# A lookup in a loop's last round replaced by a gather, with a branch on three engines

## The chip, the cores and the metric

The kernel runs on one core of a Trainium2 chip. The metric is the device time of one execution in microseconds (us); of several runs the median is given.

## The reference, cut to what matters

A recommendation model (DLRM). For each of 2048 samples, one row of 128 numbers is taken from each of 26 tables; together with the sample's dense row that makes 27 vectors. All 351 products of two of them, and the dense row, go through three dense layers.

```python
e = jnp.stack([tbl_0[ids[:, 0]], tbl_1[ids[:, 1]], ..., tbl_25[ids[:, 25]]], axis=1)   # 2048 x 26 x 128
sd = jnp.einsum('bfd,bd->bf', e, r_dense_features)
ss = jnp.einsum('bfd,bgd->bfg', e, e)
z = jnp.concatenate([r_dense_features, sd, ss[:, iu, ju]], axis=1)      # iu, ju: the pairs f < g
h = jnp.concatenate([z, r_dense_features], axis=1)
h = jnp.maximum(h @ W_top1 + b_top1, 0.0)      # to 512
h = jnp.maximum(h @ W_top2 + b_top2, 0.0)      # to 256
y = h @ W_top3                                 # to 1
```

Six tables have 1000 rows, eleven 1250, eight 12500 and one 125000.

## The kernel before, in words

**Tiles and pairs.** The 2048 samples are 16 tiles of 128; two tiles (q = 0 and q = 1) are a pair, so there are pairs 0 to 7. `FINAL` will be the name of pair 7.

**Two ways to a table's rows.** For 17 tables GpSimd issues one indirect DMA per tile and table (L341, "gather"), which brings 128 rows into `rows`. TensorE transposes them against an identity, in five groups of up to four vectors ("turn" 0 to 4, L666), into one of three PSUM banks `psT`; ScalarE copies each group into `emb` (L412). The other nine tables, the smallest (`PICKED`, numbers k = 0 to 8), are held in SBUF, each as two parts `high` and `low` that add up to it. VectorE builds a one-hot matrix for a table and both tiles of a pair (`mark`, L547, `hot`, three buffers in turn), and TensorE multiplies each part with it (`look`, L647), once per 125 rows: 8 or 10 products for each part. ScalarE copies the result for tile 0 into `emb` (L402) and that for tile 1 into `side` (L403), from where one copy per pair puts all nine in their places (`place`, L428). A lookup serves the next pair: the round of pair p looks up for pair p + 1.

**Products and layers.** `products` (L696) makes the pair products of 128 samples in two banks of 64 matmuls. VectorE turns them (`turn_gram`, L573) and packs them (L581), TensorE transposes the features (L709), ScalarE copies them (L442), and layers 1 to 3 follow (L719, L728, L741, L749), with ScalarE's activations in between (L452, L460) and a copy and a store of the result (L468, L470).

**Order.** The order on every engine is written out by hand; engines meet by semaphores. On TensorE, pair 0 is written out, pairs 1 to 6 are six rounds of a hardware loop (L796, counter `pair`), and pair 7 is written out behind it. Each `step(pair, q)` has its tile's turns with other work laid between (`STAGES`; lookups only in steps of q = 1), then the features and layer 1 of the tile before, and its own products. ScalarE has pairs 2 to 6 as rounds of a loop, VectorE pairs 1 to 6. On GpSimd and SyncE nothing is a loop: the list of DMAs stands written out. In the second half of pair 7 the stages are `LAST_STAGES`.

**Extra gathers.** Pair 0 takes two of the nine tables (7 and 8, `EXTRA`) by gather as well, into `extra`, because their SBUF copies are loaded later.

A transfer that GpSimd issues waits for the transposes that last read the buffer (`transposed`, L337). A turn on TensorE waits for its gathers and for the copy that empties its bank.

Of the kernel before, what the change touches and what calls it, by code (L numbers as in the profile page):

```python
# [40 lines left out]
NP = 9  # L41
# [29 lines left out]
HOTS = 3  # L71
# [53 lines left out]
def build(nc, dense, ids, picks, tables, w1_pairs, w1_dense, b1, w2, b2, w3, out):  # L125
    with ExitStack() as ctx:
# [55 lines left out]

        h1_whole = [psH1[:, m, :] for m in range(M1)]
# [43 lines left out]

        def is_pair(pair, n):

            return isinstance(pair, int) and pair == n  # L230
# [10 lines left out]
        def previous(pair, x, looks):  # L241


            if is_pair(pair, 0):
                history = [((1, "look", g), -1, FIRST_BANK[kind, g]) if kind == "look" else
                           ((0, kind, g), 0, FIRST_BANK[kind, g]) for kind, g in FIRST]
                if looks:
                    history += [((1, kind, g), 0, SECOND_BANK[kind, g]) for kind, g in SECOND]
            else:
                history = [(y, pair - 1, BANK[y]) for y in PASSAGE]  # L250
                history += [(y, pair, BANK[y]) for y in PASSAGE if looks or y[1] == "turn"]

            at = max(n for n, (y, _, _) in enumerate(history) if y == x)
            for y, which, bank in reversed(history[:at]):
                if bank == history[at][2]:
                    return moved(which, y)
            return None
# [13 lines left out]
        def _(sp):  # L271
# [39 lines left out]
            for pair in range(1, PAIRS_OF_TILES):  # L311
# [5 lines left out]
                if pair < PAIRS_OF_TILES - 1:  # L317
                    for k in range(HOTS, NP):
                        load_picks(pair + 1, k)

        @block.gpsimd
        def _(pool):
# [23 lines left out]
            def gather_extra(q):  # L346

                for n, k in enumerate(EXTRA):
                    f = PICKED[k]
                    pool.indirect_dma_start(  # L350
                        out=extra[:, q, n, :], out_offset=None, in_=tables[f],
                        in_offset=bass.IndirectOffsetOnAxis(ap=idx[:, q, f:f + 1], axis=0),
                    ).then_inc(extra_gathered[q], 16)
# [3 lines left out]
            gather_extra(0)  # L357
            pool.wait_ge(rest_ids_loaded, 16)
            gather(0, 1)
            gather_extra(1)  # L360
            for pair in range(1, PAIRS_OF_TILES):
                gather(pair, 0)
                gather(pair, 1)

        @block.scalar
        def _(act):
# [10 lines left out]
            def move_extra(q):  # L377
# [3 lines left out]
                else:  # L381
# [5 lines left out]
                                   *((look_moved, len(EXTRA)) if q == 0 else (extra_moved, 1)))  # L387

# [32 lines left out]
            def place(pair, fresh):  # L421

                act.wait_ge(look_moved, NP * pair + NP)
# [3 lines left out]
                n = NP - len(EXTRA) if fresh else NP  # L427
# [3 lines left out]
            def fill(pair, q, stage, fresh, looks):  # L431
                for kind, g in stage:
                    if kind == "turn":
                        move_turn(pair, q, g, fresh)
                    elif looks:
# [36 lines left out]
            def step(pair, q, looks):  # L472
# [5 lines left out]
                fill(pair, q, STAGES[q][2], False, looks)  # L478
                take_features(*before(pair, q))
# [41 lines left out]
            fill(final, 1, LAST_STAGES[0], False, False)  # L521
            hidden2(final - 1, 1)
# [16 lines left out]
        def _(dve):  # L539
# [76 lines left out]
            def step(pair, looks):  # L616
# [5 lines left out]
                if looks:  # L622
                    for k in range(HOTS, NP):
                        mark(pair + 1, k, False)
                turn_gram(pair, 1)
# [6 lines left out]
        def _(pe):  # L632
# [25 lines left out]

            def turn(pair, q, g):
# [9 lines left out]
            def pass_on(pair, q, stage, looks):  # L669
                for kind, g in stage:  # L670
                    x = (q, kind, g)
                    if (kind == "turn" or looks) and previous(pair, x, looks) is not None:
# [7 lines left out]
            def products(pair, q, bank):  # L680

                if bank == 0:

                    pe.wait_ge(*moved(pair, (q, "turn", NG - 1)))
                    if q == 0:
                        pe.wait_ge(look_moved, NP * pair + NP)
# [66 lines left out]
            def step(pair, q, looks):  # L753
# [6 lines left out]
                pass_on(pair, q, STAGES[q][2], looks)  # L760
                layer1_dense(*before(pair, q))
# [40 lines left out]
            pass_on(final, 1, LAST_STAGES[0], False)  # L802
            layer2(final - 1, 1)
            pass_on(final, 1, LAST_STAGES[1], False)
# [55 lines left out]
```

## Time and profile before

| what | value |
|---|---|
| median of 3 runs | 377.02 us (376.61 to 377.12) |
| the profiled execution's own time | 375.77 us |
| its span | 374.0 us |
| PE busy | 345.2 us (92%) |
| PE weight loads busy | 322.1 us (86%) |
| DVE busy | 232.8 us (62%) |
| ACT busy | 153.7 us (41%) |
| POOL busy | 262.1 us (70%) |
| granted TensorE clock | full in all slices |

PE is TensorE, PEld its weight loads, DVE VectorE, ACT ScalarE, POOL GpSimd, SP SyncE. The span runs from the first to the last instruction; the execution's own time is 1.77 us longer. Busy time of a matmul overlaps that of its neighbours, and the time between two instructions' starts is the better measure of what one costs. "issue" as a releaser means that the profile shows nothing the engine waited for.

### The profile page before, as it was taken

The numbers are of one execution on the slowest core, as the hardware profiler recorded it, in microseconds if no ns is written. First come the engines' busy times: TensorE is split into PE (matmuls) and PEld (weight loads), VectorE is DVE, ScalarE is ACT, GpSimd is POOL, SyncE is SP. The second block draws the span as 40 slices with busy tenths as digits, with TensorE's granted clock in tenths as the row PEclk, the third lists the DMA queues.
The fourth block names the chain that finished last, engine by engine and source line by source line (L and its number), as shares of the span: only waits on it lengthen the run. The fifth ranks groups of instructions, "written<-read, shape, count | busy, mean of one in ns | idle before, by whom it ended". The sixth has DMA issues, their size and how long they took to land.

```text
span 374.0 us, 14838 instructions
## 1 busy us (share of the span) xinstructions
PE 345.2 (92%) x6476; PEld 322.1 (86%) x6476; DVE 232.8 (62%) x134; ACT 153.7 (41%) x393; POOL 262.1 (70%) x284
## 2 busy tenths in 40 slices
PE   1877997899999999999999999999999999999977
PEld 1766897789998899989998899988999899988875
DVE  4796998187925788087861879247980878612330
ACT  1688272236324443245322363244431554223723
POOL 6777777777777777777777777777777777777100
PEclk9999999999999999999999999999999999999999
DMA  6993479222322233223231323222232212121000
GB/s 164 261 230 83 121 190 253 60 76 75 76 68 63 71 77 70 64 61 80 70 78 49 77 65 81 65 62 71 71 74 61 61 56 56 49 56 53 24 4 2
DMA packets 23798, 31.10 MB, mean 83 GB/s; under 512 B 6706, under 2 KB 17858, under 8 KB 23772
## 3 DMA queue, kind: packets, MB, share of 16 engines
q0 software_dynamic: 8832, 18.11, 18.9%
q1 hardware_dynamic: 14908, 12.62, 13.6%
q8 instruction: 19, 0.31, 0.3%
q14 instruction: 7, 0.06, 0.0%
q10 hardware_dynamic: 32, 0.01, 0.0%
HBM read 30.70 MB, written 0.01 MB: 82 GB/s over the span
## 4 chain that ended last, share of the span: by engine, by line
PE 82%; DVE 9%; issue 5%; ACT 2%; DMA 1%; SPq 0%; ACTq 0%; DVEq 0%
PE psT L647 34%; PE psG L696 13%; PE psM L728 12%; PE psT L666 8%; PE psM L741 7%; DVE hot L547 6%; PE psM L719 3%; DVE low L562 2%; PE psM L749 2%; DMA raw<-tbl 1%; PE psM L709 1%; ACT emb L412 0%; PE psT L728 0%; DVE gram L573 0%; ACT h L452 0%
## 5 line engine op out<-in xcount | busy, mean ns | idle before, releaser
L341 POOL DMA_INDIRECT rows<-tbl,idx x272 | 257.4, 946 | 83.8 <-issue 80.8
L547 DVE TENSOR_TENSOR hot<-ids_here,psR 125x2048 fp32r<-125x2048 int16 (+1 forms) x70 | 169.4, 2451 | 17.0 <-PE psT L647 12.4
L573 DVE STREAM_TRANSPOSE gram<-psG 128x864 f32<-128x864 f32 (+1 forms) x32 | 43.4, 1441 | 110.6 <-PE psG L696 110.6
L647 PE MATMUL psT<-hot,high 125*128 125x256 f32 x596 | 86.8, 289 | 6.6 <-DVE low L562 4.6
L647 PEld LDWEIGHTS psT<-hot,high 125*128 125x128 f32 x596 | 75.7, 189 | 9.7 <-issue 4.9
L647 PE MATMUL psT<-hot,low 125*128 125x256 f32 x596 | 82.7, 282 | 0.0
L647 PEld LDWEIGHTS psT<-hot,low 125*128 125x128 f32 x596 | 76.1, 188 | 0.0
L402 ACT COPY emb<-psT 128x128 f32<-128x128 f32 x70 | 28.5, 407 | 97.2 <-PE psT L647 91.9
L696 PE MATMUL psG<-emb 128*27 128x27 f32 x4096 | 54.7, 193 | 7.9 <-issue 3.1
L696 PEld LDWEIGHTS psG<-emb 128*27 128x27 f32 x4096 | 45.0, 104 | 18.4 <-issue 13.2
L412 ACT COPY emb<-psT 128x512 f32<-128x512 f32 (+1 forms) x80 | 43.6, 557 | 18.2 <-PE psT L666 18.2
L728 PE MATMUL psM<-feat,w1p 117*128 117x128 f32 x372 | 46.2, 280 | 0.1
L666 PE MATMUL psT<-ident,rows 128*128 128x128 f32 x288 | 43.1, 275 | 3.0 <-DMA rows<-tbl,idx 1.5
L728 PEld LDWEIGHTS psM<-feat,w1p 117*128 117x128 f32 x372 | 42.9, 192 | 1.3 <-ACT feat L442 0.6
L452 ACT ACTIVATE h<-psM,b1s 128x128 f32<-128x128 f32 x62 | 17.8, 368 | 62.6 <-PE psM L728 62.6
L666 PEld LDWEIGHTS psT<-ident,rows 128*128 128x128 f32 x288 | 32.6, 141 | 5.9 <-issue 4.1
L741 PE MATMUL psM<-h,w2s 128*128 128x128 f32 x256 | 31.8, 276 | 0.7 <-issue 0.7
L741 PEld LDWEIGHTS psM<-h,w2s 128*128 128x128 f32 x256 | 30.0, 192 | 1.0 <-issue 0.7
L403 ACT COPY side<-psT 128x128 f32<-128x128 f32 x70 | 23.3, 333 | 0.0
L428 ACT COPY emb<-side 128x1152 f32<-128x1152 f32 (+1 forms) x8 | 19.3, 2416 | 0.0
L460 ACT ACTIVATE h<-psM,b2s 128x128 f32<-128x128 f32 x32 | 10.1, 366 | 19.2 <-PE psM L741 19.2
L719 PE MATMUL psM<-xT,w1x 128*128 128x128 f32 x124 | 16.4, 275 | 0.0
(38 smaller groups left out, 124.4 us busy)
## 6 DMA issues: line engine op xcount, KB each, us to landing
ids_here<-picks SPq DMA_DIRECT2D x70, 64.0 KB, 3.0
rows<-tbl,idx POOLq DMA_INDIRECT x272, 3.1
raw<-tbl SPq DMA_DIRECT2D x6, 448.0 KB
raw<-tbl SPq DMA_DIRECT2D x3, 560.0 KB
rows<-dense SPq DMA_DIRECT2D x16, 64.0 KB
w1p<-w_pairs SPq DMA_DIRECT2D x1, 702.0 KB
gram<-w_dense SPq DMA_DIRECT2D x1, 512.0 KB, 10.2
w2s<-w SPq DMA_DIRECT2D x1, 512.0 KB
```

What stands on the lines that cost most here:

```text
L341: pool.indirect_dma_start(out=rows[q][:, s, :], out_offset=None, in_=tables[f], in_offset=bass.IndirectOffsetOnAxis(ap=idx[:, tile, f:f + ...
L402: nc.scalar.copy(emb[0][:, :, NR + g], bank[:, 0, :])
L403: nc.scalar.copy(side[:, g, :], bank[:, 1, :]).then_inc(look_moved, 1)
L412: last = nc.scalar.copy(emb[q][:, :, slots[0]:slots[-1] + 1], bank[:, 0:len(slots), :].rearrange("d s b -> d b s"))
L547: nc.vector.tensor_tensor(hot[k % HOTS][:, 0:ch, :], ids_here[k][0:KR, :].unsqueeze(1).broadcast_to([KR, ch, 2 * P]), psR[0:KR, row_at[ch] ...
L573: nc.vector.transpose(dst, src).then_inc(gram_turned, 1)
L647: last = nc.tensor.matmul(bank[:, 0:2, :], part, one, start=(m == 0), stop=(m == len(parts) - 1))
L666: last = nc.tensor.transpose(bank[:, j, :], rows[q][:, s, :], ident[:, :])
L696: last = nc.tensor.matmul(psG[c * SLOT:c * SLOT + NV, bank, g * NV:(g + 1) * NV], emb[q][:, b, 0:NV], emb[q][:, b, 0:NV], start=True, stop ...
L719: nc.tensor.matmul(where[m], w1x[:, m * P:(m + 1) * P], xT[q][:, :], stop=False, start=(m == 0 or (m == M1 // 2 and where is h1_halves)))
L728: last = nc.tensor.matmul(where[m], w1p[:, k, m * P:(m + 1) * P], feat[:, k, :], start=False, stop=(done is not None and m == ms[-1] and k ...
L741: last = nc.tensor.matmul(psH2[:, m, :], w2s[:, k, m * P:(m + 1) * P], h1[:, k, :], start=(k == 0), stop=(k == M1 - 1))
```

## The change

The ninth table's rows (k = 8, called `LATE`) of pair 7 come by two gathers, one a tile, into the buffer `extra`. Each is transposed into PSUM bank `psT[2]` (`turn_late`) and copied into `emb` (`move_late`). The sixth round of the loops, which would look them up, skips that lookup by a branch on the loop's counter, on TensorE, ScalarE and VectorE; the other rounds run through the same branch into the lookup. SyncE leaves out the load of that table's indices for pair 7. The copy `place` of pair 7 has eight tables.

```diff
+        late_banks = [psT[2], psT[2]]
...
+        LATE = NP - 1
+        FINAL = PAIRS_OF_TILES - 1
...
-                history = [(y, pair - 1, BANK[y]) for y in PASSAGE]
+                gone = (1, "look", LATE)
+                history = [(y, pair - 1, BANK[y]) for y in PASSAGE if not (is_pair(pair, FINAL) and y == gone)]
...
                     for k in range(HOTS, NP):
-                        load_picks(pair + 1, k)
+                        if (pair + 1, k) != (FINAL, LATE):
+                            load_picks(pair + 1, k)
...
-                for n, k in enumerate(EXTRA):
+                for n, k in enumerate([LATE] if is_pair(pair, FINAL) else EXTRA):
...
-            for pair in range(1, PAIRS_OF_TILES):
+            for pair in range(1, FINAL):
                 gather(pair, 0)
                 gather(pair, 1)
+            for q in range(2):
+                gather_extra(FINAL, q)
+                gather(FINAL, q)
...
+            def move_late(q):
+
+                act.wait_ge(extra_turned, 2 + q)
+                emb_free(FINAL, q)
+                nc.scalar.copy(emb[q][:, :, NR + LATE], late_banks[q][:, 0, :]).then_inc(extra_moved, 1)
...
-                act.wait_ge(look_moved, NP * pair + NP)
+                act.wait_ge(look_moved, NP * pair + (LATE if is_pair(pair, FINAL) else NP))
...
-                n = NP - len(EXTRA) if fresh else NP
+                n = NP - len(EXTRA) if fresh else LATE if is_pair(pair, FINAL) else NP
...
+                    elif looks and g == LATE and not isinstance(pair, int):
+
+                        with act.If(pair < FINAL - 1):
+                            move_look(pair + 1, g, False)
...
                 fill(pair, q, STAGES[q][2], False, looks)
+                if q == 0 and is_pair(pair, FINAL):
+                    move_late(0)
...
             fill(final, 1, LAST_STAGES[0], False, False)
+            move_late(1)
             hidden2(final - 1, 1)
...
-                    for k in range(HOTS, NP):
+                    for k in range(HOTS, LATE):
                         mark(pair + 1, k, False)
+
+                    with dve.If(pair < FINAL - 1):
+                        mark(pair + 1, LATE, False)
...
+            def turn_late(q):
+
+                pe.wait_ge(extra_gathered[q], 16 * len(EXTRA) + 16)
+                nc.tensor.transpose(late_banks[q][:, 0, :], extra[:, q, 0, :], ident[:, :]).then_inc(extra_turned, 1)
...
+                    if looks and x == (1, "look", LATE) and not isinstance(pair, int):
+
+                        with pe.If(pair < FINAL - 1):
+                            pe.wait_ge(*previous(pair, x, looks))
+                            look(pair + 1, g)
+                        continue
...
+                    if is_pair(pair, FINAL):
+                        pe.wait_ge(extra_moved, 2 + q)
...
+                if q == 0 and is_pair(pair, FINAL):
+
+                    pe.wait_ge(*moved(FINAL, (0, "turn", 2)))
+                    turn_late(0)
                 layer1_dense(*before(pair, q))
                 turn_features(*before(pair, q))
                 products(pair, q, 0)
...
             pass_on(final, 1, LAST_STAGES[0], False)
+            turn_late(1)
             layer2(final - 1, 1)
+            pe.wait_ge(extra_moved, 3)
             pass_on(final, 1, LAST_STAGES[1], False)
```

**TensorE, in the loop, from lookup 7 on.** `hot` are the one-hot matrices. Before:

```order
L647 MATMUL psT<-hot,high 128x256 x9
L647 MATMUL psT<-hot,low 128x256 x10
L674 REGISTER_ALU
L636 REGISTER_ALU [waits look_moved]
L647 MATMUL psT<-hot,high 128x256 [waits hot_ready]
L647 MATMUL psT<-hot,high 128x256 x9
L647 MATMUL psT<-hot,low 128x256 x10
L715 REGISTER_ALU
L719 MATMUL psM<-xT,w1x 128x128 [waits h1_ready]
L719 MATMUL psM<-xT,w1x 128x128 x3
```

Now (L673 is the lookup, L758 layer 1's dense part):

```order
L673 MATMUL psT<-hot,high 128x256 x9
L673 MATMUL psT<-hot,low 128x256 x10
L705 COMPARE_AND_BRANCH
L706 REGISTER_ALU
L662 REGISTER_ALU [waits look_moved]
L673 MATMUL psT<-hot,high 128x256 [waits hot_ready]
L673 MATMUL psT<-hot,high 128x256 x9
L673 MATMUL psT<-hot,low 128x256 x10
L705 UNCONDITIONAL_BRANCH
L754 REGISTER_ALU
L758 MATMUL psM<-xT,w1x 128x128 [waits h1_ready]
```

The lookup of table 8 stands between a comparing branch and the jump at the end of its block; nothing else is moved in the loop.

**TensorE, pair 7, second half, from turn 0 on.** Before:

```order
L666 MATMUL psT<-ident,rows 128x128 [waits dense_loaded1,gathered1_0,turn_moved]
L666 MATMUL psT<-ident,rows 128x128 x3
L741 MATMUL psM<-h,w2s 128x128 [waits h1_ready] x4
L741 MATMUL psM<-h,w2s 128x128 x4
L666 MATMUL psT<-ident,rows 128x128 [waits gathered1_1,turn_moved]
L666 MATMUL psT<-ident,rows 128x128 x3
L666 MATMUL psT<-ident,rows 128x128 [waits gathered1_2,turn_moved]
L666 MATMUL psT<-ident,rows 128x128 x3
```

Now:

```order
L697 MATMUL psT<-ident,rows 128x128 [waits dense_loaded1,gathered1_0,turn_moved]
L697 MATMUL psT<-ident,rows 128x128 x3
L688 MATMUL psT<-ident,extra 128x128 [waits extra_gathered1]
L780 MATMUL psM<-h,w2s 128x128 [waits h1_ready] x4
L780 MATMUL psM<-h,w2s 128x128 x4
L697 MATMUL psT<-ident,rows 128x128 [waits gathered1_1,turn_moved,extra_moved]
L697 MATMUL psT<-ident,rows 128x128 x3
L697 MATMUL psT<-ident,rows 128x128 [waits gathered1_2,turn_moved]
L697 MATMUL psT<-ident,rows 128x128 x3
```

One transpose is added behind turn 0, and turn 1 waits for its copy.

**ScalarE, pair 7, from the activations of layer 1 on** (L472, those of layer 2 are L480). Before:

```order
L452 ACTIVATE h<-psM,b1s 128x128 [waits l1_done,l2_done]
L452 ACTIVATE h<-psM,b1s 128x128 x3
L428 COPY emb<-side 128x9x128 [waits gram_done,look_moved]
L412 COPY emb<-psT 128x128x4 [waits gram_done,transposed]
L418 COPY xT<-psT 128x128 [waits l1_done]
L460 ACTIVATE h<-psM,b2s 128x128 [waits l3_done,l2_done]
L460 ACTIVATE h<-psM,b2s 128x128
L412 COPY emb<-psT 128x128x4 [waits gram_done,transposed] x2
```

Now:

```order
L472 ACTIVATE h<-psM,b1s 128x128 [waits l1_done,l2_done]
L472 ACTIVATE h<-psM,b1s 128x128 x3
L444 COPY emb<-side 128x8x128 [waits gram_done,look_moved]
L428 COPY emb<-psT 128x128x4 [waits gram_done,transposed]
L434 COPY xT<-psT 128x128 [waits l1_done]
L403 COPY emb<-psT 128x128 [waits gram_done,extra_turned]
L480 ACTIVATE h<-psM,b2s 128x128 [waits l3_done,l2_done]
L480 ACTIVATE h<-psM,b2s 128x128
L428 COPY emb<-psT 128x128x4 [waits gram_done,transposed] x2
```

The copy out of `side` has eight tables instead of nine, and a copy of the late table's rows is added behind `xT`.

## Rows read from the trace of the kernel before

**Rows 1.** The page: the span, and how long each engine was busy.

```profile
span 374.0 us, 14838 instructions
PE 345.2 (92%) x6476; PEld 322.1 (86%) x6476; DVE 232.8 (62%) x134; ACT 153.7 (41%) x393; POOL 262.1 (70%) x284
```

**Rows 2.** Waits, 116 to 335 us: engine, line, releaser: us in total, times, longest.

```profile
PE psT L666 <- issue: 1.2, 5, 0.5
```

**Rows 3.** Timeline of PE, 316 to 374: start, us, what, count [idle before].

```profile
322.47 1.36 PE L647 MATMUL psT<-hot,high 125*128 125x256 f32 x10
...
324.87 1.36 PE L647 MATMUL psT<-hot,high 125*128 125x256 f32 x10
326.07 1.36 PE L647 MATMUL psT<-hot,low 125*128 125x256 f32 x10
327.27 1.05 PE L719 MATMUL psM<-xT,w1x 128*128 128x128 f32 x8
...
341.14 1.71 PE L696 MATMUL psG<-emb 128*27 128x27 f32 x114
343.51 0.30 PE L696 MATMUL psG<-emb 128*27 128x27 f32 x14 [0.67 <-issue]
...
350.49 1.04 PE L666 MATMUL psT<-ident,rows 128*128 128x128 f32 x8
351.45 0.60 PE L749 MATMUL psM<-h,w3s 128*1 128x128 f32 x4
351.98 0.65 PE L666 MATMUL psT<-ident,rows 128*128 128x128 f32 x4
...
355.49 0.38 PE L666 MATMUL psT<-ident,rows 128*128 128x128 f32 x2
...
360.07 1.16 PE L696 MATMUL psG<-emb 128*27 128x27 f32 x115 [1.55 <-issue]
...
363.52 0.49 PE L741 MATMUL psM<-h,w2s 128*128 128x128 f32 x3 [0.65 <-issue]
```

**Rows 4.** DMA queue with code, whole execution, then 330 to 374: packets, MB, share.

```profile
q8 instruction: 19, 0.31, 0.3%
...
q8 instruction: 6, 0.10, 0.8%
```

**Rows 5.** Timeline of ACT, 289 to 374: a lookup's copy, then pair 7.

```profile
327.47 0.40 ACT L402 COPY emb<-psT 128x128 f32<-128x128 f32 x1 [1.88 <-PE psT L647]
...
340.31 0.39 ACT L412 COPY emb<-psT 128x256 f32<-128x256 f32 x1 [0.35 <-PE psT L666]
...
347.81 2.43 ACT L428 COPY emb<-side 128x1152 f32<-128x1152 f32 x1
349.99 0.67 ACT L412 COPY emb<-psT 128x512 f32<-128x512 f32 x1
350.53 0.30 ACT L418 COPY xT<-psT 128x128 f32<-128x128 f32 x1
350.69 0.66 ACT L460 ACTIVATE h<-psM,b2s 128x128 f32<-128x128 f32 x2
```

**Rows 6.** The page's group of gathers: count, busy us, mean ns, idle before, releaser.

```profile
L341 POOL DMA_INDIRECT rows<-tbl,idx x272 | 257.4, 946 | 83.8 <-issue 80.8
```

**Rows 7.** Timeline of POOL, 250 to 374: the last gather.

```profile
346.91 0.94 POOL L341 DMA_INDIRECT rows<-tbl,idx  x1 [0.30 <-issue]
```

**Rows 8.** Timeline of DVE, 314 to 336: the last round's `mark` 6 to 8.

```profile
315.76 8.29 DVE L547 TENSOR_TENSOR hot<-ids_here,psR 125x2560 fp32r<-125x2560 int16 x3 [0.79 <-PE psT L647]
```

**Rows 9.** Timeline of PE, whole execution: entry of the loop, starts of two rounds.

```profile
72.58 0.30 PE L696 MATMUL psG<-emb 128*27 128x27 f32 x13 [0.87 <-issue]
...
160.29 1.09 PE L666 MATMUL psT<-ident,rows 128*128 128x128 f32 x8 [0.16 <-issue]
...
204.09 1.09 PE L666 MATMUL psT<-ident,rows 128*128 128x128 f32 x8 [0.47 <-issue]
```

**Rows 10.** DMA issues, 120 to 330: count, median us to landing.

```profile
rows<-tbl,idx POOLq DMA_INDIRECT x169, 2.5
```

More of the change, by code:

```diff
@@ L344, in gather, with gather_extra @@
                             ).then_inc(gathered[q][g], 16)
-            def gather_extra(q):
-                for n, k in enumerate(EXTRA):
+            def gather_extra(pair, q):
+                for n, k in enumerate([LATE] if is_pair(pair, FINAL) else EXTRA):
                     f = PICKED[k]
@@ L351, in gather_extra @@
                         out=extra[:, q, n, :], out_offset=None, in_=tables[f],
-                        in_offset=bass.IndirectOffsetOnAxis(ap=idx[:, q, f:f + 1], axis=0),
+                        in_offset=bass.IndirectOffsetOnAxis(ap=idx[:, 2 * pair + q, f:f + 1], axis=0),
                     ).then_inc(extra_gathered[q], 16)
@@ L356, in _ @@
             gather(0, 0)
-            gather_extra(0)
+            gather_extra(0, 0)
             pool.wait_ge(rest_ids_loaded, 16)
             gather(0, 1)
-            gather_extra(1)
-            for pair in range(1, PAIRS_OF_TILES):
+            gather_extra(0, 1)
+            for pair in range(1, FINAL):
                 gather(pair, 0)
                 gather(pair, 1)
+            for q in range(2):
+                gather_extra(FINAL, q)
+                gather(FINAL, q)
         @block.scalar
@@ L684, in products @@
                     pe.wait_ge(*moved(pair, (q, "turn", NG - 1)))
+                    if is_pair(pair, FINAL):
+                        pe.wait_ge(extra_moved, 2 + q)
                     if q == 0:
-                        pe.wait_ge(look_moved, NP * pair + NP)
+                        pe.wait_ge(look_moved, NP * pair + (LATE if is_pair(pair, FINAL) else NP))
                     else:
```

## The prediction

> **What bounds the kernel now.** I began with the shares of busy time: PE is busy for 345.2 of 374.0 us [rows 1]. Shares are an average, so the waits come next. From 116 to 335 us, five rounds of the loop, PE waits 1.2 us in all, each time at the loop's back edge and for nothing that the profile shows [rows 2]. So a microsecond taken from PE inside the loop ends the loop a microsecond earlier. Pair 7 is different. PE's timeline has three gaps there in the middle of runs of matmuls that wait for no data: 0.67, 1.55 and 0.65 us [rows 3]. Six packets of instructions (0.10 MB) arrive in that stretch [rows 4], so I read the gaps as PE waiting for its code. And from 347 to 352 us ScalarE works without a pause at what PE needs: the copy out of `side`, turn 0's, `xT`, two activations [rows 5].
>
> One more view matters, GpSimd's. Of its 83.8 us idle between gathers, 80.8 are issue; with 257.4 us busy over 272 gathers that is 1.25 us each, back to back through the whole kernel [rows 6]. The page's share of 70% [rows 1] hides that it has almost no free time. It is not the bound, but is no more than some microseconds behind it: the last gather starts at 346.91 us [rows 7], and PE reads it at 355.49 [rows 3].
>
> **What the change removes.** In the sixth round, lookup 8: 20 matmuls, from 324.87 to 327.27 in PE's timeline, 2.40 us [rows 3]. No wait stands ahead of it and none behind it, and what comes next (layer 1's dense part, the features, the products) needs only things that were ready long before, so the 2.40 us come off the path. VectorE loses a `mark` of 8.29 / 3 = 2.76 us [rows 8] and ScalarE two copies, the first of 0.40 us [rows 5]. Both engines wait for PE there (ScalarE 1.88 us ahead of that copy), so these are worth nothing.
>
> **The branches.** Each of PE's six rounds gets a comparing branch ahead of lookup 8 and a jump behind it. Each comes behind 20 matmuls that last 2.40 us (322.47 to 324.87, rows 3); the sequencer can issue those ahead of the array, so the branch lies beside them. The nearest price in the trace is the loop's back edge, with a gap of 1.2 / 5 = 0.24 us on the mean [rows 2] and at most 0.47 [rows 9]; it follows a run of very short matmuls, which leave the sequencer no lead. Bounds for a round: 0 and 0.47. I take 0, as long matmuls are in hand; if that cover were gone, six rounds would cost 1.4 us at the mean and 2.8 at the most. On VectorE, marks 6 to 8 end at 315.76 + 8.29 = 324.05 us [rows 8] and PE takes the last at 324.87 [rows 3]: 0.8 us of slack for a branch. On ScalarE the 1.88 us of waiting [rows 5] cover it.
>
> The Trainium skill's page "Advanced Engine Details and Errata", section Control Flow Timing, gives about 108 ns for a compare-and-branch and 51 ns for a plain one. As an estimate from that page, six rounds in the open would be 0.95 us; no row shows such a branch by itself, and the back edge's row gives more.
>
> **Pair 7, first half.** One transpose is added behind turn 4. Eight take 1.04 us from first start to last end and four 0.65 [rows 3], so one more is 0.10. ScalarE then copies it, behind turn 4's copy, which ends at 340.70; a copy of that shape takes 0.40 [rows 5], so it is done at about 341.1 plus a signal. The first product started at 341.14 and would start at some 341.3. But 114 matmuls later the same run stops for code for 0.67 us [rows 3]; the code was asked for earlier, and that gap shrinks by what the start loses. I take 0.05 us for this half; bounds 0, and 0.3 if the gap doesn't shrink.
>
> **Pair 7, second half.** I work in the old clock. The copy out of `side` has eight of nine tables: 2.43 / 9 = 0.27 us less. So turn 0's copy starts at 349.72 and `xT` at 350.26; the late copy follows as the activations follow `xT` now, 0.16 behind, at 350.42, and ends at 350.82 [rows 5]. PE began turn 1 at 350.49 [rows 3]; behind one more transpose it would begin at 350.6, but now waits for that copy, until about 350.95 with a signal. Turns 1 and 2 are 0.44 each and layer 3's four matmuls 0.53 (351.45 to 351.98), which puts turn 3 at 352.36 in place of 351.98 [rows 3]: 0.4 us. What follows turn 3 (its copy, the features, layer 1, the products) is a chain, so they reach the end. Bounds: 0, if the late copy is through as fast as it takes its place in the queue, and 0.7, if it holds ScalarE for its whole 0.40.
>
> **GpSimd.** Two more gathers, 2.5 us, both ahead of the last ones. The slot at 346.91 [rows 7], before the very last, is now the fourth of turn 3, which had 344.41; the new last starts at 349.41. A gather lands 2.5 us after its issue [rows 10]: 349.4 for turn 3, and PE comes there at 352.36 - 2.40 + 0.05 = 350.0. A slack of 351.98 - 344.41 - 2.5 = 5.1 us falls to 0.6. Turn 4's lands at 351.9 and is wanted at 355.49 + 0.4 - 2.35 = 353.5. I take 0; bounds 0 and 1.0, since a gather whose data queue behind a packet of code may land later.
>
> **Code.** Some ten instructions more stand ahead of the gaps of 1.55 and 0.65 us, so the gaps fall some five matmuls earlier in the program. The first shrinks if its request goes out sooner, but then more work is left behind the second. I take 0; bounds -0.5 and 0.5.
>
> **Sum.** -2.40 (lookup) + 0 (branches) + 0.05 + 0.40 (pair 7) + 0 (gathers) + 0 (code) = -1.95 us. The profiled execution's own time of 375.77 us (span 374.0) becomes 373.8. The median of the runs shown, 377.02, is 1.25 above it, and the same difference gives **375.1 us**. All terms at their better ends give 374.1 us, all at their worse ends 379.9.
>
> **Rivals.** *Gathers late.* GpSimd has no idle time and the slack at turn 3 is 0.6 us; against it, landing in the loop is quick. Data 1.1 us later than I say make PE wait 0.5 us, 1.6 us later 1.0: 375.6 to 376.1. *Branches in the open.* If the sequencer has no lead at lookup 8, six rounds at 0.24 us are 1.4 us, and the time 376.5, which is no change that can be told. For it speaks the back edge's gap, against it the long matmuls. *Slower: the loop's code no longer stays.* Of 19 packets of code 6 come in pair 7 [rows 4], and 13 fit the run-in and one pass of the loop, so the loop is fetched once and kept. If the jumps made PE fetch in each round, at the price of the gap at the loop's entry, 0.87 us [rows 9], six rounds would be 5.2 us and the time 380.3. From 0.45 us a round on (2.7 us in six, against 1.95 + 0.75) it makes the kernel slower. Against it speaks that the back edge, a longer jump, shows 0.24 us only.
>
> The Trainium skill's page "Runtime: NRT & Kernel Launch", section Instruction fetch mechanics, has that rule: a taken branch whose target isn't held makes the sequencer fetch it before it goes on. By this rule the time would be the 380.3 us of this rival only if the target were out of reach; the trace shows the back edges without such a gap.
>
> **Chances.** A measurement of this kernel can tell 0.2% from no change, 0.75 us. The forecast, within about 0.7 us: 0.66. Gathers late: 0.14, nearly all of it still faster. Branches in the open: 0.13, two thirds of it no change. Code refetched: 0.05, slower. Something else at the end: 0.02. From these, faster 0.81, within 0.2% 0.12, slower 0.07. For 8 in 10 the range is 374.4 to 376.6: the forecast's own, the late gathers and the mean case of the open branches.
>
> **What would show it.** Right: PE's sixth round is 2.4 us shorter and the others keep their 204.09 - 160.29 = 43.80 us [rows 9]; no gap at either end of lookup 8; no packet of code in the loop after its first pass; the gap of 0.67 us is smaller by what the first product starts late; ahead of turn 1 PE waits some 0.4 us for the late copy; the last gather starts at 349.4 and PE doesn't wait for `rows` at turn 3. Wrong: if the rounds grow, the branches cost; if PE waits for a gather in pair 7, GpSimd has become the bound there; if neither is seen and the time is over 376.3 us, I have misread what paces the end.

## The result

The changed kernel took 372.99 us (median of 7 runs, 372.52 to 374.58) against 377.02 before (7 runs, 375.0 to 379.4). The ratio is 0.9917, with a 95% interval from 0.989 to 0.9945: it is faster by 0.55 to 1.1%. I had said 375.1, at the lowest 374.4. The direction was right, and the time lies outside the range.

One ratio of this kernel doesn't say much, as its runs scatter. Timed twice more, the changed kernel gave 373.91 us (ratio 0.9928, 0.9899 to 0.9956; 12 runs) and 374.20 (0.996, 0.9934 to 0.9986; 12 runs). Its 31 runs have a median of 374.03 us. The medians of before in the three later groups were 376.37, 376.52 and 376.40. So by the medians the gain is some 2.3 to 2.5 us (2.5 and 2.2 in the two groups that timed both; their ratios say 2.7 and 1.5), where the first pair of medians says 4.0 and the two profiled executions 1.5 (375.77 and 374.32).

The page of the changed kernel, to set beside [rows 1]:

```profile
span 372.5 us, 14819 instructions
PE 344.0 (92%) x6458; PEld 320.6 (86%) x6458; DVE 230.0 (62%) x133; ACT 153.4 (41%) x393; POOL 263.4 (71%) x286
...
q8 instruction: 19, 0.31, 0.3%
```

Fewer PE instructions, more of GpSimd, and 19 packets of code as before. The timeline of PE at the place of the sixth round's lookups and in pair 7 (start, us, engine, line, what, count, idle before; L673 is the lookup, L758 the dense part of layer 1, L697 a turn, L688 the late transpose, L735 the products, L780 and L788 layers 2 and 3):

```profile
323.39 1.36 PE L673 MATMUL psT<-hot,high 125*128 125x256 f32 x10
324.59 1.36 PE L673 MATMUL psT<-hot,low 125*128 125x256 f32 x10
325.79 1.06 PE L758 MATMUL psM<-xT,w1x 128*128 128x128 f32 x8
...
338.39 0.27 PE L688 MATMUL psT<-ident,extra 128*128 128x128 f32 x1
...
339.82 1.35 PE L735 MATMUL psG<-emb 128*27 128x27 f32 x111
341.54 0.31 PE L735 MATMUL psG<-emb 128*27 128x27 f32 x17 [0.37 <-issue]
...
346.49 0.66 PE L697 MATMUL psT<-ident,rows 128*128 128x128 f32 x4
346.99 0.27 PE L688 MATMUL psT<-ident,extra 128*128 128x128 f32 x1
347.10 1.95 PE L780 MATMUL psM<-h,w2s 128*128 128x128 f32 x16
348.90 1.09 PE L697 MATMUL psT<-ident,rows 128*128 128x128 f32 x8
349.92 0.60 PE L788 MATMUL psM<-h,w3s 128*1 128x128 f32 x4
350.45 0.66 PE L697 MATMUL psT<-ident,rows 128*128 128x128 f32 x4
...
357.88 1.19 PE L735 MATMUL psG<-emb 128*27 128x27 f32 x119 [1.26 <-issue]
361.61 0.94 PE L780 MATMUL psM<-h,w2s 128*128 128x128 f32 x7 [1.34 <-issue]
```

Lookup 7 (323.39 to 325.79) is followed at once by layer 1: lookup 8 is gone and the taken branch left no gap. In [rows 3] layer 1 came 2.40 us later behind lookup 7's end. Ahead of turn 1 (348.90) there is no gap either. The three gaps that I put down to code are there, three to four matmuls earlier in the program: 0.37, 1.26 and 1.34 in place of 0.67, 1.55 and 0.65.

The page and the timeline don't say where the scatter sits. For that I took from each trace the start of each run of matmuls (its first weight load), and added up for each round of the loop the four runs of 128 product matmuls (from a run's start to the next work's) and all else:

```
                     loop  rounds 1 to 5, each:      round 6:            products,    pair 7, first to
                     entry all but products          all but products    24 runs      last weight load
before               73.04 36.16 to 36.26            36.20               45.07        36.45
before_2             72.00 36.15 to 36.26            36.15               46.56        36.75
after                72.67 36.16 to 36.30            33.78               46.45        36.40
again  (after)       72.88 36.17 to 36.27            33.80               44.44        38.33
after_3 (after)      73.19 36.15 to 36.26            33.83               45.54        36.25
branch_only          73.54 36.16 to 36.26            36.22               45.81        36.35
add_only             72.49 36.15 to 36.24            36.18               45.26        36.49
skip_only            74.24 36.15 to 36.24            33.76               45.92        37.64
```

Four readings. All but the products takes the same in every trace, to 0.15 us a round. The sixth round is shorter by 2.40 us exactly when the lookup is skipped. The 24 runs of products scatter by 2.1 us and the entry by 2.2, whatever the kernel. And pair 7 takes 36.3 to 36.8 us, with two exceptions, of which more below.

before_2 is the kernel before once more (one run, 376.39 us). I had expected its entry between 72.5 and 74.3 us, the products at 44.4 to 46.5 and pair 7 at 36.3 to 36.5; all three came out just beyond (72.00, 46.56, 36.75), and only the rest of the rounds was as expected. Eight traces bound this scatter, they don't exhaust it.

The scatter has a second source, TensorE's granted clock. Of the 72 executions of before in the three later groups, 44 had a mean granted clock of 0.999 or more, and their median is 375.48 us; the other 28, at 0.986 to 0.995, have 377.49. Of the changed kernel's 31, 20 at 0.999 or more have 373.59 us and 11 below that 374.50. In the trace of skip_only, whose mean is 0.986, one of the stretches at the lower clock lies ahead of the loop. PE's timeline (L669 is the lookup) and the view of busy time in stretches (us, then each engine's busy time, then the granted clock PEclk, DMA share, GB/s):

```profile
33.58 2.19 PE L669 MATMUL psT<-hot,low 125*128 125x256 f32 x10
```

```profile
33.60:41.30 7.70, 6.51 (x153) 5.95 (x152) 5.42 (x3) 3.37 (x5) 5.87 (x7) 0.56 0.26 67
```

Ten such matmuls take 1.36 us at the full clock. This trace has the latest entry of the eight, 74.24 us.

### The profile page after: what moved, and what is told of

It is laid out like the page before. It is cut to its first block, busy times and chain, and to the rows that moved or that the text cites. A ratio compares the mean times of both kernels' runs of the same rounds, so it can differ in the third digit from the quotient of the medians.

```text
span 372.5 us, 14819 instructions
## 1 busy us (share of the span) xinstructions
PE 344.0 (92%) x6458; PEld 320.6 (86%) x6458; DVE 230.0 (62%) x133; ACT 153.4 (41%) x393; POOL 263.4 (71%) x286
## 4 chain that ended last, share of the span: by engine, by line
PE 82%; DVE 11%; issue 5%; DMA 1%; ACT 1%; SPq 0%; DVEq 0%
PE psT L673 33%; PE psG L735 13%; PE psM L767 12%; PE psT L697 8%; PE psM L780 8%; DVE hot L570 7%; PE psM L758 3%; PE psM L788 2%; DVE low L585 2%; PE psM L748 1%; DMA ids_here<-picks 1%; PE psT L767 0%; DVE gram L596 0%; ACT high L385 0%; ACT psM L384 0%
## 5 line engine op out<-in xcount | busy, mean ns | idle before, releaser
L570 DVE TENSOR_TENSOR hot<-ids_here,psR 125x2048 fp32r<-125x2048 int16 (+1 forms) x69 | 166.7, 2445 | 14.5 <-PE psT L673 10.0
L673 PE MATMUL psT<-hot,high 125*128 125x256 f32 x586 | 85.5, 289 | 7.8 <-DVE low L585 5.9
L673 PEld LDWEIGHTS psT<-hot,high 125*128 125x128 f32 x586 | 74.4, 189 | 11.2 <-issue 5.0
L673 PE MATMUL psT<-hot,low 125*128 125x256 f32 x586 | 81.4, 282 | 0.0
L673 PEld LDWEIGHTS psT<-hot,low 125*128 125x128 f32 x586 | 74.8, 188 | 0.0
L735 PE MATMUL psG<-emb 128*27 128x27 f32 x4096 | 55.1, 193 | 6.8 <-issue 2.0
L735 PEld LDWEIGHTS psG<-emb 128*27 128x27 f32 x4096 | 45.1, 104 | 16.9 <-issue 11.2
L697 PE MATMUL psT<-ident,rows 128*128 128x128 f32 x288 | 43.1, 276 | 2.3 <-issue 2.0
L472 ACT ACTIVATE h<-psM,b1s 128x128 f32<-128x128 f32 x62 | 17.7, 368 | 62.3 <-PE psM L767 62.3
L697 PEld LDWEIGHTS psT<-ident,rows 128*128 128x128 f32 x288 | 32.6, 140 | 5.6 <-issue 5.0
L780 PE MATMUL psM<-h,w2s 128*128 128x128 f32 x256 | 31.8, 276 | 1.3 <-issue 1.3
L780 PEld LDWEIGHTS psM<-h,w2s 128*128 128x128 f32 x256 | 30.0, 192 | 1.7 <-issue 1.4
L444 ACT COPY emb<-side 128x1152 f32<-128x1152 f32 (+2 forms) x8 | 19.0, 2372 | 0.0
L480 ACT ACTIVATE h<-psM,b2s 128x128 f32<-128x128 f32 x32 | 10.0, 364 | 19.8 <-PE psM L780 19.8
L758 PE MATMUL psM<-xT,w1x 128*128 128x128 f32 x124 | 16.5, 275 | 0.0
```

The lines of the kernel that those rows point to most:

```text
L570: nc.vector.tensor_tensor(hot[k % HOTS][:, 0:ch, :], ids_here[k][0:KR, :].unsqueeze(1).broadcast_to([KR, ch, 2 * P]), psR[0:KR, row_at[ch] ...
L673: last = nc.tensor.matmul(bank[:, 0:2, :], part, one, start=(m == 0), stop=(m == len(parts) - 1))
L697: last = nc.tensor.transpose(bank[:, j, :], rows[q][:, s, :], ident[:, :])
L735: last = nc.tensor.matmul(psG[c * SLOT:c * SLOT + NV, bank, g * NV:(g + 1) * NV], emb[q][:, b, 0:NV], emb[q][:, b, 0:NV], start=True, stop ...
L758: nc.tensor.matmul(where[m], w1x[:, m * P:(m + 1) * P], xT[q][:, :], stop=False, start=(m == 0 or (m == M1 // 2 and where is h1_halves)))
L780: last = nc.tensor.matmul(psH2[:, m, :], w2s[:, k, m * P:(m + 1) * P], h1[:, k, :], start=(k == 0), stop=(k == M1 - 1))
```

## The experiments

**The changed kernel again.** No edit.

> The changed kernel once more, unchanged, for a second pair of traces and a better ratio. Theory A (the sum of the prediction): 1.95 us faster than before, a ratio of 0.9948. Theory B (what two kinds of run already show, 375.0 to 379.4 before and 372.5 to 374.6 now): the runs scatter by some 2 us for a reason that has nothing to do with the change, in the runs of short product matmuls (L696/L735), whose length in the two traces differs by up to 0.35 us each; then the ratio lies between the two traces' 0.996 and the first 0.992, and in a new trace the same runs of products differ again, while everything else is the same to 0.06 us. Theory C: the change itself makes the product runs shorter or longer, and the same rounds are long again.

373.91 us, ratio 0.9928. The trace is the more telling of the two: PE got to pair 7 1.7 us earlier than in the first (332.21 and 333.91 us) and lost all of it. Its timeline at turn 3:

```profile
348.07 0.60 PE L788 MATMUL psM<-h,w3s 128*1 128x128 f32 x4
350.26 0.63 PE L697 MATMUL psT<-ident,rows 128*128 128x128 f32 x4 [1.59 <-DMA rows<-tbl,idx]
```

GpSimd's timeline of the same execution, at the start and at the end:

```profile
27.66 0.94 POOL L348 DMA_INDIRECT rows<-tbl,idx  x1 [1.30 <-DMA idx<-ids]
...
347.50 0.95 POOL L348 DMA_INDIRECT rows<-tbl,idx  x1 [0.30 <-issue]
...
350.00 0.94 POOL L348 DMA_INDIRECT rows<-tbl,idx  x1 [0.30 <-issue]
```

PE was done with layer 3 and waited 1.59 us for turn 3's rows. They had been asked for at 347.50; PE went on at 350.26, 2.76 later. GpSimd was 1.4 us later than in the first trace (last gather at 350.00 and 348.63). 1.0 us of that is its wait at 27.66 us for the indices, 1.30 in place of the usual 0.30; with no other idle time it has nothing to make it up with. So there are two chains, TensorE's and GpSimd's, and either can set the end. Theory B held for the rounds (another trace, the same kernel, products 44.44 in place of 46.45 us), but it had said that all else stays the same to 0.06 us, and pair 7 took 1.9 us longer. Theory C, that the change alters the products, fell.

**The branches alone.** The branch goes round lookup 8 on all three engines, with a condition that always holds:

```diff
-                    elif looks:
+                    elif looks and g == NP - 1 and not isinstance(pair, int):
+                        with act.If(pair < PAIRS_OF_TILES - 1):
+                            move_look(pair + 1, g, False)
+                    elif looks:
                         move_look(pair + 1, g, False)
```

(and the same around `mark` and `look`)

> Before, with the branch around lookup 8 on TensorE, ScalarE and VectorE, but on a condition that holds in every round, so that nothing is skipped; nothing else is changed. Theory A: the branch lies beside matmuls in hand, 0 us. Rival, branches in the open: 0.24 us a round, 1.4 us slower. Rival, code refetched: 5.2 us slower and packets of code in every round.

376.12 us, ratio 0.9988 (0.9956 to 1.002), and rounds like all others. But this run doesn't test the branches, for the program that ran had none. Its trace has the 14838 instructions of before and no comparing branch at lookup 8; its condition holds for every value of the counter, which is likely why, though nothing shows it. In the table it counts as before once more.

What tests them is the trace of the changed kernel. The comparing branch ahead of lookup 8 (count, then shortest, middle and longest in ns, first and last start in us) and PE's timeline around the first of these lookups:

```profile
L705 PEldq COMPARE_BRANCH  x6: 77/80/208, 103.9 to 323.7; - x6
```

```profile
106.03 1.36 PE L673 MATMUL psT<-hot,high 125*128 125x256 f32 x10
107.22 1.37 PE L673 MATMUL psT<-hot,low 125*128 125x256 f32 x10
108.43 1.05 PE L758 MATMUL psM<-xT,w1x 128*128 128x128 f32 x8
```

The sequencer did the branch at 103.9 us, 2.1 us before lookup 8's first matmul, and from there to the next work it is 2.40 us, as before. In the table, rounds 1 to 5, in which it isn't taken, are those of before to 0.05 us. In the sixth it is taken (the 208 ns), and that round is shorter by the whole 2.40 us. From 120 to 330 us no packet of PE's code arrives (queue q8). So the branches cost nothing that shows, and both rivals about branches fell. The jump behind the lookup has no record of its own.

**The additions alone.** The changed kernel without branches and with lookup 8 in every round; gathers, transposes, copies and waits of pair 7 are all there:

```diff
-                        with pe.If(pair < FINAL - 1):
-                            pe.wait_ge(*previous(pair, x, looks))
-                            look(pair + 1, g)
-                        continue
```

(and the same on the other two engines, with the counts of before)

> The changed kernel without its branches, with lookup 8 done in all six rounds (its result for pair 7 is overwritten by the late table's rows or lies unused): only what the change adds, two gathers, two transposes, two copies and their waits. Theory A: 0.45 us slower than before, with PE waiting about 0.4 us ahead of turn 1 of pair 7's second half. Theory B (the first trace after the change): the additions cost 0 to 0.2 us, since pair 7 took 38.59 us in place of 38.64: the gap for code takes up the first, and ScalarE is early enough for the second.

376.29 us, ratio 1.000 (0.9963 to 1.0038), pair 7 in 36.49 us, beside 36.35 to 36.75 without the additions: nothing that shows, as theory B had it. There is a wait ahead of turn 1, of 0.17 us and not 0.4 (timeline of PE's weight loads):

```profile
350.13 0.86 PEld L691 LDWEIGHTS psT<-ident,rows 128*128 128x128 f32 x8 [0.17 <-ACT emb L402]
```

**The skip alone.** The changed kernel without `turn_late`, `move_late` and the late gathers.

> The changed kernel without the late gathers, transposes and copies: the ninth table is left out for pair 7 (its place in emb keeps the rows of pair 6). Only the branches and the skipped lookup. Theory A: 2.40 us faster than before, as the sixth round loses 20 matmuls and nothing takes their place. Theory B: the same 2.4 less what the tail's gaps for code give back, so 2.1 to 2.7. If the true gain of the whole change is 3.1 or more, this should show more than 2.4, and the surplus would be in the loop's rounds 1 to 5 or in pair 7.

374.61 us, ratio 0.9943 (0.9912 to 0.9974), so 2.1 us with an uncertainty of 1.2. The sixth round lost 2.4 us. This trace ended late, since the entry came at 74.24 us, as told above, and pair 7 took 37.64 us; PE's timeline shows where in pair 7:

```profile
359.98 1.16 PE L729 MATMUL psG<-emb 128*27 128x27 f32 x115 [1.80 <-issue]
361.07 3.48 PE L774 MATMUL psM<-h,w2s 128*128 128x128 f32 x16
```

Sixteen matmuls that take 1.95 us elsewhere took 3.48. (At this place in before it is 2.70 us from their start to the next work, with the gap of 0.65 for code in it, and here 3.27.) The same view of stretches as above:

```profile
360.00:361.10 1.10, 1.10 (x116) 1.06 (x116) 0.00 (x0) 0.00 (x0) 0.00 (x0) 1.00 0.05 15
361.10:364.00 2.90, 2.90 (x19) 2.90 (x16) 2.77 (x3) 0.00 (x0) 0.00 (x0) 0.56 0.00 0
```

The granted clock was at its lower level, 1.2 GHz, for most of that stretch, after a gap of 1.80 us for code a little before. Another gap of this size (1.84 us, in branch_only) had no such stretch behind it, so a gap doesn't always do it.

**More gathers.** `[LATE]` becomes `[LATE, LATE, LATE]`, so that four gathers are added that nobody reads.

> The changed kernel with the late table gathered three times for each tile of pair 7 in place of once (two into room that nobody reads): four gathers more, 5.0 us more for GpSimd ahead of turn 3's and 4's rows, and no work more for any other engine. Theory B: turn 3's last gather is issued at 346.1 + 5.0 = 351.1 (352.5 where the indices were late), its data free PE 2.65 us later, at 353.8, where PE was at 350.45: 3.3 us slower than the changed kernel, and up to 5.0 where GpSimd was the later chain already. Theory A (slack of 0.6 us at turn 3): 4.4 us slower. If gathers don't matter: 0.

379.36 us (4 runs), ratio 1.0096: 5.3 us more than the changed kernel's 374.03, above the 3.3 to 5.0 of theory B. PE's timeline, and then the view of the stretch behind it:

```profile
353.90 0.63 PE L697 MATMUL psT<-ident,rows 128*128 128x128 f32 x4 [3.84 <-DMA rows<-tbl,idx]
...
355.95 2.77 PE L767 MATMUL psM<-feat,w1p 117*128 117x128 f32 x12
```

```profile
355.90:358.50 2.60, 2.60 (x14) 2.60 (x13) 0.00 (x0) 0.00 (x0) 0.00 (x0) 0.50 0.00 0
```

Turn 3 starts at 353.90, where 353.8 was forecast from GpSimd's chain alone: 3.45 us later than in the changed kernel's first trace. So the floor that GpSimd sets is understood. The other part is new: some 2 us behind the end of a wait of 3.84 us the granted clock is 0.50, and 12 matmuls of layer 1 take 2.77 us in place of 1.54. From turn 3 to the last weight load it is 21.4 us in place of 19.8. In this trace the wait cost more than its length.

**Indices earlier.** To take away GpSimd's wait at 27 us:

```diff
-            sp.dma_start(idx[:, 0, :], ids[:, 0, :]).then_inc(first_ids_loaded, 16)
+            sp.dma_start(idx[:, 0:2, :], ids[:, 0:2, :]).then_inc(first_ids_loaded, 16)
...
-            pool.wait_ge(rest_ids_loaded, 16)
             gather(0, 1)
             gather_extra(0, 1)
+            pool.wait_ge(rest_ids_loaded, 16)
```

> The changed kernel, with the gather indices of tiles 0 and 1 loaded together at the start, the rest later, and GpSimd's wait for the rest moved from ahead of tile 1's gathers to ahead of pair 1's. In the second trace of the changed kernel GpSimd waited 1.30 us for that load at 27.66 us, issued its last gather at 350.00 in place of 348.63, and PE waited 1.59 us for turn 3's rows. Theory B (two chains, the end is set by the later one): without that wait the last gather goes out by 348.7 in every execution, PE waits at most 0.5 us at turn 3, and the median falls by 0 to 1 us against the changed kernel; the slow executions lose more than the fast ones. Theory A (PE alone sets the end): no difference.

374.03 us, ratio 0.995 (0.9926 to 0.9975). GpSimd no longer waits for indices behind its first gather, its last gather goes out at 348.69 us, and PE doesn't wait at turn 3. But the median is that of the changed kernel (373.91, 374.20): the gain of 0 to 1 us that theory B had did not show, and I can't say that it exists. Seven of its 12 executions were below the full mean clock, which blurs the comparison.

**No gathers from pair 1 on.** The scatter of the products asked for a cause of its own. Rows of pair 0 are used for all pairs.

```diff
-            for pair in range(1, PAIRS_OF_TILES):
-                gather(pair, 0)
-                gather(pair, 1)
```

> Before, without any gather from pair 1 on: the rows of pair 0 are used again for all pairs, so that GpSimd and its DMAs are still in the loop. It asks what makes the runs of 128 product matmuls (L696) last 1.55 to 2.49 us in the loop, with 1.26 of scatter a round between traces, and why pair 7's last two, which run when GpSimd has finished, go at 1.34 us for 137. Theory B1 (GpSimd's gathers, by their DMAs or their issue, slow them): each run goes at 1.2 to 1.3 us, the four of a round at some 5 us in place of 7.5, and a round at 41.2 in place of 43.7. Theory B2 (it is the sequencer's own pace, the loop, ScalarE or VectorE): no change, 7.5 us a round.

361.99 us, ratio 0.9618 (2 runs). Two runs of products of the same round of the loop, first in the kernel before, then without gathers:

```profile
122.46 1.80 PE L696 MATMUL psG<-emb 128*27 128x27 f32 x128
127.07 1.86 PE L696 MATMUL psG<-emb 128*27 128x27 f32 x128
```

```profile
121.05 1.27 PE L693 MATMUL psG<-emb 128*27 128x27 f32 x128
125.12 1.27 PE L693 MATMUL psG<-emb 128*27 128x27 f32 x128
```

The 24 runs sum to 31.8 us in place of 44.4 to 46.6. From start to the next work three of a round's four take 1.2 to 1.3 us, and the last one, where the loop's back edge follows, 1.5 to 1.7. The gathers make them longer and uneven. B1 held, B2 fell.

**Plain DMAs in their place.** What of a gather does it, the data or the issue?

```diff
+                    for s in slots:
+                        if s > 0:
+                            sp.dma_start(rows[q][:, s, :], tables[VECTORS[s]][0:P, :]).then_inc(brought[q][g], 16)
```

> Before, with each gather from pair 1 on replaced by a plain DMA of 128 neighbouring rows of the same table into the same place, issued by SyncE behind the same waits: the same 64 KB each and nearly the same times, but GpSimd idle. Without any gathers a run of 128 product matmuls takes 1.27 us, with them 1.8 to 2.0. If the traffic into SBUF slows the matmuls, they stay at 1.8 to 2.0 us and a round at 43.7. If it is the gathers' issue on GpSimd (its descriptors), the runs go at 1.27 us, a round takes 41.5 and the kernel some 362 us.

361.51 us, ratio 0.9615 (2 runs). The page of this kernel, then PE's timeline:

```profile
PE 334.2 (93%) x6476; PEld 316.4 (88%) x6476; DVE 232.8 (65%) x134; ACT 154.0 (43%) x393; POOL 36.9 (10%) x46
...
HBM read 30.70 MB, written 0.01 MB: 85 GB/s over the span
```

```profile
121.60 1.27 PE L706 MATMUL psG<-emb 128*27 128x27 f32 x128
```

All 30.70 MB are read as before, and still such a run takes 1.27 us; the 24 sum to 32.1 us. So it isn't the number of bytes. It is the gathers' issue on GpSimd, or the way in which their data come (their packets are larger, some 2 KB against 0.6 KB, and their rows lie scattered in the table); the runs don't tell these apart.

**The late gather last.** On top of early_ids, tile 1's late gather, transpose and copy go behind those of turn 4.

```diff
-            for q in range(2):
-                gather_extra(FINAL, q)
-                gather(FINAL, q)
+            gather_extra(FINAL, 0)
+            gather(FINAL, 0)
+            gather(FINAL, 1)
+            gather_extra(FINAL, 1)
...
             pass_on(final, 1, LAST_STAGES[3], False)
+            pe.wait_ge(*moved(final, (1, "turn", 2)))
+            turn_late(1)
```

> early_ids, and the late table's gather for tile 1 is issued behind all others of pair 7 instead of ahead of them, transposed behind turn 4 (into the bank that turn 2 has left) and copied behind turn 4's copy. So turn 3's and turn 4's rows are asked for 1.25 us earlier, and PE has no wait for a copy ahead of turn 1; the gather that is now last is issued at 348.7 and its data free PE at 351.3, while PE comes to it at about 353.9. Theory B: PE never waits for turn 3's rows, the executions in which it did get 0.5 to 1.6 us faster, and the median falls by 0.3 to 0.8 us against the changed kernel. Rival: the waits at turn 3 are rare, no difference in the median. Slower by 0.4 if the new copy holds back the products behind it.

373.16 us (9 runs), ratio 0.9918 (0.9885 to 0.9951), beside 374.20 and 0.996 (0.9934 to 0.9986) of the changed kernel in the same group. It has the lower median by 1.0 us; the two intervals overlap, so it is likely the better kernel and not shown to be. Its one trace has no wait at turn 3 and the shortest pair 7 of all with gathers, 36.19 us.

**The changed kernel a third time.**

> The changed kernel once more, beside late_last on the same chip, for the size of the change. By the traces so far (sixth round shorter by 2.40 us, branches 0, pair 7 the same to 0.1 us) 2.4 us faster than before, a ratio of 0.9936, and not the 1.95 of the prediction; where GpSimd is the later chain, up to 1.6 us of it are lost.

374.20 us, ratio 0.996 (0.9934 to 0.9986): the 0.9936 that was expected lies just inside the interval's lower end. No wait at turn 3 in its trace; pair 7 took 36.25 us.

## Why the prediction was wrong

**The base, and one term of the sum.** All terms at their better ends gave 374.1 us, so the 372.99 measured can't come from the terms alone. The range was laid around 377.02 us, the median of three runs. Over 17 to 35 runs at a time the same kernel has 376.4 to 376.5: 0.5 to 0.6 us of the miss. The second part is the step "pair 7, second half", 0.40 us, with the first half's 0.05: in all, the additions cost nothing that shows. Without these two my working gives 376.4 - 2.4 = 374.0, which is the median of 31 runs (374.03). The rest, 1.0 us, is in the first seven runs of the changed kernel, whose median was low. Six of these seven had the full mean clock, where of the other 24 runs 14 had it; the 20 runs with it have a median of 373.59 us, which would account for 0.4 us, and 0.6 stays open. A base from three runs, 0.5 us apart, was too narrow for a kernel whose runs differ by 4 us: nothing in my sum had an end for the scatter.

**The lookup: right.** 2.40 us said, 2.40 measured (36.2 to 33.8 in all three traces of the changed kernel), and the clearest number of the case.

**The branches: right,** 0 said, and no trace has more; the sequencer was 2.1 us ahead. What they would cost in the open, no run shows. The Trainium skill's page "Advanced Engine Details and Errata", section Control Flow Timing, gives about 108 ns for a compare-and-branch; the records here have 77 to 93 ns where it isn't taken and 208 where it is.

**Pair 7, first half: small, as said, but not for my reason.** The late copy ran from 339.16 to 339.56 us and the first product started at 339.82, so the copy didn't hold it. Behind turn 4's start that is 1.70 us, and it was 1.59 before (339.55 to 341.14): the transpose alone. The gap for code behind it fell from 0.67 to 0.37, as foreseen. But it isn't a fixed size that shrinks: before_2 has 1.08 there.

**Pair 7, second half: the step that failed.** I had PE wait for the late copy ahead of turn 1, put turn 3 0.4 us later, and called all behind turn 3 a chain that carries this to the end. In the changed kernel, ScalarE's copies:

```profile
345.84 2.11 ACT L444 COPY emb<-side 128x1024 f32<-128x1024 f32 x1
347.72 0.66 ACT L428 COPY emb<-psT 128x512 f32<-128x512 f32 x1
348.26 0.28 ACT L434 COPY xT<-psT 128x128 f32<-128x128 f32 x1
348.41 0.43 ACT L403 COPY emb<-psT 128x128 f32<-128x128 f32 x1
```

ScalarE did as I had it: from the start of the activations to the end of the late copy 4.01 us (344.83 to 348.84), forecast 4.03. PE came later than I had it: 1.66 us from the activations to turn 0 (346.49), where I had read 1.42 from one trace (346.79 to 348.21). One run of products lies between them, and it took 1.83 us to turn 0 in place of 1.59; such runs scatter by this much. So less was left to wait for. From turn 0's first weight load to turn 1's, PE took 2.17 us in all four traces without the late copy there, and 2.41 to 2.54 in the six with it: 0.11 for the transpose and 0.13 to 0.26 for the wait. By turn 3 that is 0.2 to 0.3 us (3.96 to 4.09 behind turn 0, against 3.77 in before) in place of 0.4.

And it didn't reach the end. Turn 3's copy on ScalarE, and the weight load on PE that needs the feature copy behind it, in before:

```profile
353.03 0.59 ACT L412 COPY emb<-psT 128x512 f32<-128x512 f32 x1 [0.63 <-PE psT L666]
```

```profile
354.05 1.42 PEld L728 LDWEIGHTS psM<-feat,w1p 117*128 117x128 f32 x12 [0.25 <-ACT feat L442]
```

and turn 3's copy in the changed kernel:

```profile
351.16 0.59 ACT L428 COPY emb<-psT 128x512 f32<-128x512 f32 x1 [0.35 <-PE psT L697]
```

In before, ScalarE begins this copy 1.05 us behind turn 3's start and PE then waits 0.25 us; in the changed kernel it is 0.71 us and there is no wait. From turn 3 to that weight load it is 2.07 to 2.11 us in the four traces without the late copy and 1.73 in after, after_3, add_only and early_ids. The 0.34 us so gained are the 0.2 to 0.3 lost ahead of it. Why ScalarE begins earlier, no run shows: that the two cancel is luck. My sum had a slip besides: turns 1 and 2 take 0.96 us in the row (350.49 to 351.45), not twice 0.44, so that by my own rows the term was 0.46.

**Gathers: priced at 0, and a rival, "gathers late".** Both are true, in different executions. In the first trace there was slack of some 1.7 us (rows at about 348.8, turn 3 at 350.45), in the second a wait of 1.59, in the third a slack of some 0.5. The 0.6 us that I gave is one value of a difference that moves by 3 us. From the issue of turn 3's last gather until PE went on it took 2.76 us in again and 2.54 in more_gathers, where I had 2.5.

**Code: 0 can't be told from what was measured.** The gaps of 1.55 and 0.65 us became 1.26 and 1.34: as foreseen the first shrank and the second grew, by 0.4 in all. But before_2 has 1.26 and 0.93, and again 1.73 and 1.34, so these gaps move by as much as my bounds from trace to trace. The last weight load comes 36.2 to 36.5 us after the start of pair 7 with the additions (again and more_gathers apart), and 36.4 to 36.8 without (skip_only apart).

**Code refetched, the slower rival: excluded.** 19 packets of PE's code before and after, none between 120 and 330 us.

## What to carry to other kernels

Before a range is laid around a time, look at how far the runs of the kernel before lie apart; if few are given, ask which part of the profile could scatter, and here that was the short matmuls beside an engine that issues gathers without a pause, and the granted clock. Before an ablation is read, look in its trace for what it was to add: the run with the branches alone had none. An engine with a busy share of 70% can be a chain of its own: multiply the count of its instructions by their step (1.25 us by 278 is 348 of 372.5) and compare with the span, then see which of the two chains is later in each execution. A branch on a loop's counter is free where long work is in hand on the engine, so skipping work in one round needs no second copy of the loop's body.

## What the runs showed of the hardware

Gathers issued by GpSimd slow TensorE's short matmuls: 128 products of 27 columns take 1.27 us without them and some 1.8 to 2.0 with them, which is 12.7 to 14.8 us over the 24 runs of the loop, the largest loss that I found. The same number of bytes by plain DMAs costs next to nothing of it (0.3 us). The Trainium skill's page "SBUF — State Buffer", section SBUF: two separate sides, has it that engine and DMA sides can't contend and that PE never waits on another engine; the plain DMAs agree with that (1.27 us), the gathers don't (1.8 to 2.0 us), unless what they slow is not the array's access to memory but the issue of its instructions. No run here tells that.

Fetching code isn't hidden behind matmuls this short. In pair 7, 256 products in a row go at some 10 ns each (137 in 1.34 us), and PE stands for 1.2 to 1.8 us in the first and 0.7 to 1.3 us in the second gap for code (in skip_only, at the lower clock, there is no second). That these gaps are for code is inferred from the packets: in every trace the gap ends 1.3 to 1.6 us after one has come, in the kernel before at 360.07 and 358.75 us.

The granted clock fell to 0.50 after a wait of 3.84 us, and in skip_only to 0.56 (mean of a stretch) after a gap of 1.80; after one of 1.84 us in branch_only it did not. Ahead of the loop, a gap of 1.82 us was followed by a stretch at the lower clock in skip_only and by none in after, in the same place. So these traces give no length of gap that decides it.
